# Polynomial attention: the weight-value products spread between the projections, half a step later

### What does this kernel compute?

```python
# x: (64, 64, 256), float32; xn = layernorm(x)
q = proj(Wq) * (D ** -0.5)
k = proj(Wk)
v = proj(Wv)
s = jnp.einsum('bhqd,bhkd->bhqk', q, k)
attn = 1.0 + s + 0.5 * s * s
attn = jnp.where(causal, attn, 0.0)
o = jnp.einsum('bhqk,bhkd->bhqd', attn, v)
z = jnp.sum(attn, axis=-1, keepdims=True) + EPS
y = (o / z).transpose(0, 2, 1, 3).reshape(b, t, dim)
x = x + y @ Wo.T
```

### Which lines change?

`attended` of a tile is called one group at a time with projections, transposes and output products between the groups. The first tile's products run in the second half of the step (the last group at its end), the second tile's in the first half of the next step; transposes and output products follow half a step later too. `keys_or_queries` does one half (6 matmuls) a call, queries before keys. `w` gets a buffer for each tile of a pair. VectorE's and ScalarE's programs are reordered to fit. The matmuls are the same ones, and as many.

```diff
--- before.py
+++ after.py
@@ -580,7 +580,7 @@
         q2 = ph.sb("q2", [P, 2, 2, KC, 2, 2, P], F32R)
         v = ph.sb("v", [P, 2, 2, H, D1])
         square = ph.sb("square", [P, 2, 4, P])
-        w = ph.sb("w", [P, 4, 4, P])
+        w = ph.sb("w", [P, 2, 4, 4, P])
         z, rz = ph.sb("z", [P, 2, H]), ph.sb("rz", [P, 2, H])
         y = ph.sb("y", [P, 2, H, D])
         yT = ph.sb("yT", [P, 2, KC, P])
@@ -647,10 +647,10 @@
                                         rz[:, i, :].unsqueeze(2).to_broadcast([P, H, D]), ALU.mult)\
                     .then_inc(y_ready, 1)
 
-            def weighted(t, u):
+            def weighted(t, i, u):
                 dve.wait_ge(square_ready, 4 * t + u + 1)
-                wait(dve, pv_done, 4 * (t - 1) + u + 1)
-                nc.vector.scalar_tensor_tensor(w[:, u, :, :], square[:, u % 2, :, :], 1.0,
+                wait(dve, pv_done, 4 * (t - 2) + u + 1)
+                nc.vector.scalar_tensor_tensor(w[:, i, u, :, :], square[:, u % 2, :, :], 1.0,
                                                mask[:, :].unsqueeze(1).to_broadcast([P, 4, P]),
                                                ALU.add, ALU.mult).then_inc(w_ready, 1)
 
@@ -682,22 +682,14 @@
             def step(s, par):
                 p, a, e = s - 1, s - 2, s - 3
                 pp = 1 - par
-                if live(e, NP):
-                    normalised_heads(2 * e + 1, 1)
                 if live(p, NP):
                     dve.wait_ge(xT_high, p + 1)
                     nc.vector.tensor_tensor(xT[:, 1, :, :], ps_a[:, :].rearrange("p (k t) -> p k t", k=KC),
                                             xT[:, 0, :, :], ALU.subtract).then_inc(xT_ready, 1)
-                for u in range(4):
-                    if live(a, NP):
-                        weighted(2 * a, u)
-                    if u == 2 and live(e, NP):
-                        added(2 * e + 1, 1)
+                if live(a, NP):
+                    for u in range(4):
+                        weighted(2 * a, 0, u)
                 if live(p, NP):
-                    dve.wait_ge(k_high, p + 1)
-                    nc.vector.tensor_tensor(k2[:, pp, 1, :, :, :],
-                                            ps_b[:, :].rearrange("p (k i t) -> p k i t", k=KC, i=2),
-                                            k2[:, pp, 0, :, :, :], ALU.subtract).then_inc(k_ready, 1)
                     dve.wait_ge(q_high, p + 1)
                     for g in range(KC):
                         for h2 in range(2):
@@ -706,18 +698,28 @@
                                 .rearrange("p (i t) -> p i t", i=2), in_pair[:, h2:h2 + 1],
                                 q2[:, pp, 0, g, :, h2, :], ALU.mult, ALU.subtract)
                     ins.then_inc(q_ready, 1)
+                if live(e, NP):
+                    added(2 * e, 0)
+                    normalised_heads(2 * e + 1, 1)
+                if live(p, NP):
+                    dve.wait_ge(k_high, p + 1)
+                    nc.vector.tensor_tensor(k2[:, pp, 1, :, :, :],
+                                            ps_b[:, :].rearrange("p (k i t) -> p k i t", k=KC, i=2),
+                                            k2[:, pp, 0, :, :, :], ALU.subtract).then_inc(k_ready, 1)
                 if live(s, NP):
                     statistics(s, par)
                 if live(a, NP):
+                    for u in range(2):
+                        weighted(2 * a + 1, 1, u)
+                if live(s, NP):
+                    normalise(s, par)
+                if live(a, NP):
+                    for u in (2, 3):
+                        weighted(2 * a + 1, 1, u)
+                if live(e, NP):
+                    added(2 * e + 1, 1)
+                if live(a, NP):
                     normalised_heads(2 * a, 0)
-                    for u in range(4):
-                        weighted(2 * a + 1, u)
-                        if u == 1 and live(s, NP):
-                            normalise(s, par)
-                        if u == 2:
-                            added(2 * a, 0)
-                elif live(s, NP):
-                    normalise(s, par)
             tile_steps(dve, step, n=NP, lag=3)
 
         @block.scalar
@@ -748,12 +750,8 @@
                     if live(a, NP):
                         squared(2 * a, u)
                     if u == 1 and live(e, NP):
-                        heads_out(2 * e + 1, 1)
+                        heads_out(2 * e, 0)
                 if live(p, NP):
-                    act.wait_ge(k_done, p + 1)
-                    nc.scalar.activation(k2[:, pp, 0, :, :, :],
-                                         ps_b[:, :].rearrange("p (k i t) -> p k i t", k=KC, i=2), ACT.Copy)\
-                        .then_inc(k_high, 1)
                     act.wait_ge(q_done, p + 1)
                     for g in range(KC):
                         for h2 in range(2):
@@ -762,11 +760,15 @@
                                                        .rearrange("p (i t) -> p i t", i=2), ACT.Copy,
                                                        scale=in_pair[:, h2:h2 + 1])
                     ins.then_inc(q_high, 1)
+                    act.wait_ge(k_done, p + 1)
+                    nc.scalar.activation(k2[:, pp, 0, :, :, :],
+                                         ps_b[:, :].rearrange("p (k i t) -> p k i t", k=KC, i=2), ACT.Copy)\
+                        .then_inc(k_high, 1)
                 for u in range(4):
                     if live(a, NP):
                         squared(2 * a + 1, u)
-                        if u == 1:
-                            heads_out(2 * a, 0)
+                    if u == 1 and live(e, NP):
+                        heads_out(2 * e + 1, 1)
                 if live(p, NP):
                     act.wait_ge(v_done, p + 1)
                     for i in range(2):
@@ -800,7 +802,7 @@
                 for g in range(KC):
                     for h2 in range(2):
                         h = 8 * g + 2 * u + h2
-                        mm = nc.tensor.matmul(ps_o[i][:, h * D1:(h + 1) * D1], w[:, u, 2 * g + h2, :],
+                        mm = nc.tensor.matmul(ps_o[i][:, h * D1:(h + 1) * D1], w[:, i, u, 2 * g + h2, :],
                                               v[:, ap, i, h, :], start=True, stop=True)
                 mm.then_inc(pv_done, 1)
 
@@ -819,12 +821,11 @@
                                           start=(k == 0), stop=(k == KC - 1))
                 mm.then_inc(o_done, 1)
 
-            def keys_or_queries(ps, first):
-                for g in range(KC):
-                    for n, (k, (x, z)) in enumerate((k, xz) for k in range(KC) for xz in THREE_PASSES):
-                        mm = nc.tensor.matmul(ps[:, g * 2 * P:(g + 1) * 2 * P],
-                                              wqkv2[:, x, k, first + g * P:first + (g + 1) * P], xT[:, z, k, :],
-                                              start=(n == 0), stop=(n == 3 * KC - 1))
+            def keys_or_queries(ps, first, g):
+                for n, (k, (x, z)) in enumerate((k, xz) for k in range(KC) for xz in THREE_PASSES):
+                    mm = nc.tensor.matmul(ps[:, g * 2 * P:(g + 1) * 2 * P],
+                                          wqkv2[:, x, k, first + g * P:first + (g + 1) * P], xT[:, z, k, :],
+                                          start=(n == 0), stop=(n == 3 * KC - 1))
                 return mm
 
             def values(i):
@@ -839,7 +840,7 @@
 
             def step(s, par):
                 p, a, e = s - 1, s - 2, s - 3
-                pp, ap = 1 - par, par
+                pp, ap, ep = 1 - par, par, 1 - par
                 if live(p, NP):
                     pe.wait_ge(xn_ready, p + 1)
                     wait(pe, q_ready, p)
@@ -851,30 +852,43 @@
                 if live(a, NP):
                     scores(a, 2 * a, 0, ap)
                 if live(e, NP):
-                    heads_transposed(2 * e + 1, 1)
+                    attended(2 * e + 1, 1, 0, ep)
                 if live(p, NP):
                     pe.wait_ge(xT_ready, p + 1)
+                    keys_or_queries(ps_a, 0, 0)
+                if live(e, NP):
+                    heads_transposed(2 * e, 0)
+                    attended(2 * e + 1, 1, 1, ep)
+                if live(p, NP):
+                    keys_or_queries(ps_a, 0, 1).then_inc(q_done, 1)
+                if live(e, NP):
+                    attended(2 * e + 1, 1, 2, ep)
+                if live(p, NP):
                     wait(pe, v_ready, p)
-                    keys_or_queries(ps_b, E).then_inc(k_done, 1)
+                    keys_or_queries(ps_b, E, 0)
                 if live(e, NP):
-                    projected_heads(2 * e + 1, 1)
+                    projected_heads(2 * e, 0)
+                    attended(2 * e + 1, 1, 3, ep)
                 if live(p, NP):
-                    keys_or_queries(ps_a, 0).then_inc(q_done, 1)
+                    keys_or_queries(ps_b, E, 1).then_inc(k_done, 1)
                 if live(a, NP):
```

(15 more changed lines are left out.)

### What did one profiled run look like?

How to read it: one execution, slowest core, us unless ns; L and a number is a source line. 1 busy time by engine, 2 the same in 40 slices (tenths; PEclk the granted TensorE clock), 3 DMA queues, 4 the chain that set the end, 5 groups by cost and what they waited for, 6 DMA issues and landing times. The chain is left out here.

```text
span 3056.6 us, 53637 instructions
## 1 busy us (share of the span) xinstructions
PE 2634.9 (86%) x15674; PEld 2059.3 (67%) x15687; DVE 1635.3 (54%) x5365; ACT 1090.0 (36%) x2422; POOL 1049.3 (34%) x1187
## 2 busy tenths in 40 slices
PE   4999999999969998529999999968879999957774
PEld 4999999999969997415555555546657888833332
DVE  3666666666646554652233333326555555557773
ACT  2555555555524442001112222211115555534442
POOL 3444555555300000227600000027744444313564
PEclk9999999999967776569999999985559999979996
DMA  3000000000070000135322222236640000000001
GB/s 136 22 21 21 21 21 21 21 21 21 1 262 1 0 0 10 52 131 192 137 68 76 77 77 77 78 125 221 225 147 1 0 0 0 0 28 1 1 0 55
DMA packets 110897, 180.88 MB, mean 59 GB/s; under 512 B 13665, under 2 KB 86370, under 8 KB 109410
## 3 DMA queue, kind: packets, MB, share of 16 engines
q1 hardware_dynamic: 75058, 114.79, 11.1%
q0 software_dynamic: 12288, 33.57, 3.0%
q10 hardware_dynamic: 23472, 31.54, 3.0%
HBM read 116.93 MB, written 62.91 MB: 59 GB/s over the span
## 5 line engine op out<-in xcount | busy, mean ns | idle before, releaser
L405 ACT ACTIVATE xa_prob<-xa_neg_s,xa_neg_max 128x256 f32<-128x256 f32 x512 | 232.9, 502 | 272.1 <-DVE xa_neg_max L298 272.1
L1618 PE MATMUL ex_ps_h<-moew_w,ex_xT 128*128 x576 | 286.2, 619 | 20.5 <-DVE ex_xT L1676 9.7
L254 POOL TENSOR_TENSOR xa_qz<-xa_q,g_head_mask 128x512 fp32r<-128x512 f32 x256 | 266.3, 1075 | 108.9 <-DVE xa_q L361 108.9
L298 DVE CUSTOM_DVE_ANT_0 xa_neg_s<-xa_ps_s,xa_mask 128x256 f32<-128x256 f32 x512 | 196.9, 422 | 174.8 <-PE xa_ps_s L445 173.9
L472 PEld LDWEIGHTS xa_ps_o<-xa_v,xa_probT 128*128 128x128 f32 x2048 | 259.4, 193 | 12.3 <-ACT xa_probT L412 3.9
L472 PE MATMUL xa_ps_o<-xa_v,xa_probT 128*128 128x34 f32 x2048 | 254.5, 269 | 1.7 <-ACT xa_probT L412 1.4
L445 PE MATMUL xa_ps_s<-xa_kT,xa_qz 128*128 128x256 f32 x1536 | 246.3, 296 | 1.8 <-POOL xa_qz L254 1.8
L1671 DVE TENSOR_TENSOR ex_g<-ex_act_g,ex_ps_h 128x256 f32<-128x256 f32 x144 | 60.7, 422 | 309.9 <-ACT ex_act_g L1651 309.9
L998 DVE CUSTOM_DVE_ANT_0 sa_neg_s<-sa_ps_s,sa_mask 128x128 f32<-128x128 f32 x512 | 117.8, 286 | 170.5 <-PE sa_ps_s L1114 170.1
L445 PEld LDWEIGHTS xa_ps_s<-xa_kT,xa_qz 128*128 128x128 f32 x1536 | 199.5, 190 | 2.0 <-issue 2.0
L412 ACT ACTIVATE xa_probT<-xa_ps_t 128x512 f32<-128x512 f32 x256 | 151.3, 591 | 138.9 <-PE xa_ps_t L456 138.7
(11 more groups left out here) (285 smaller groups left out, 5735.4 us busy)
## 6 DMA issues: line engine op xcount, KB each, us to landing
expert_rows<-sa_zero SPq DMA_DIRECT2D x12, 1536.0 KB, 14.5
ex_xg<-expert_rows SPq DMA_DIRECT2D x144, 128.0 KB, 2.0
expert_outs<-ex_y ACTq DMA_DIRECT2D x144, 128.0 KB, 1.7
xa_ctxT<-in_ctxT_dram SPq DMA_DIRECT2D x32, 512.0 KB, 3.4
xb_ctxT<-in_ctxT_dram SPq DMA_DIRECT2D x32, 512.0 KB, 4.9
xb_ctx_rows<-in_ctx_rows_dram SPq DMA_DIRECT2D x32, 512.0 KB, 3.6
moew_w<-in_moe_w_dram ACTq DMA_DIRECT2D x8, 1024.0 KB, 5.5
g_x<-in_x_dram SPq DMA_DIRECT2D x4, 1024.0 KB, 9.9
```

Source lines behind the costliest of these rows:

```text
L254: ins = nc.gpsimd.tensor_tensor(qz[:, pp, part, g, b, :].rearrange("p (h t) -> p h t", h=HG), q2[:, pp, part, g, b * T:(b + 1) * T].unsque ...
L298: ins = nc.vector.tensor_tensor_reduce(neg_s[:, u % 2, i, :], ps_s[u % 2][:, i * S:(i + 1) * S], mask[:, u // 4, :], -1.0, 3e38, ALU.add, ...
L405: ins = nc.scalar.activation(prob[:, u % 2, i, :], neg_s[:, u % 2, i, :], ACT.Exp, bias=neg_max[:, u % 2, i:i + 1], scale=-1.0)
L1618: mm = nc.tensor.matmul(ps_h[1 - par][:, :], xT[:, 1 - par, k, :], c.w1[:, own, k, :], start=(k == 0), stop=(k == KC - 1))
```

### How fast was the old version?

| | before |
|---|---|
| time, median of 3 | 3068.27 us |
| the profiled execution: time / span | 3058.43 / 3056.6 us |
| mean granted TensorE clock | 0.886 of full |
| PE (matmul) busy | 2634.9 us, 86% |
| PEld (weight load) busy | 2059.3 us, 67% |
| DVE busy | 1635.3 us, 54% |
| ACT busy | 1090.0 us, 36% |

### What did the forecast say?

TensorE's pace at a lowered clock was taken to bound the steady attention; 3.4 us less in about 15 steps gave 50 us, less 12 us deducted, so 3030 us, range 3013 to 3056.

### Did it help?

New time over old: 0.9783, so faster.

| | before | after |
|---|---|---|
| time, median | 3067.76 us (3065.03 to 3068.76) | 3001.40 us (2997.02 to 3003.00) |
| ratio after / before | | 0.9783, 95% interval 0.9766 to 0.9800 |
| span of the profiled execution | 3056.6 us | 2998.1 us |
| mean granted TensorE clock, whole program | 0.886 | 0.903 |
| PE busy | 2634.9 us | 2587.2 us |

The gain is 66 us by the medians. The two profiled spans differ by 58.5 us: the profiled execution of before was a quick one, 3058.43 us where its timed runs begin at 3065.03. It was quick outside the attention, which the change does not touch: the rest of the program took 2708.0 us in it and 2715.1 us in the profiled execution of after.

What follows compares the result with a forecast made beforehand.

Steps and rivals of the forecast that it cites:

- what bounds the stage: Steady polynomial attention: TensorE, busy 19.47 of 19.94 us a step, sets the time; its granted clock is only 0.77 to 0.79.
- the clock falls around the blocks: Blocks of 32 weight-value records lower TensorE's clock: one took 4.61 us, its last part at 1.2 GHz, another 3.64 at 2.4.
- The step at full clock: Steady attention step with products spread and the clock at or near 2.4 GHz: 16.5 us against 19.94.
- the wait for the normalised heads: TensorE's wait before the transpose, 0.47 us, leaves the path because half a step now follows the last product.
- the 12 us taken off: Deduction from the gain for remaining clock falls, new waits on VectorE's longer order and a longer drain: 12 us.
- The sum: Attention steps at full clock: 3.4 us less in each of about 15 steps, or 50 us.
- the step before: Length of a steady attention step in the kernel before, taken as 19.94 us.
- the first two steps: Start of the attention, counted among about 15 steps that each get 3.4 us shorter.
- The way that I had named to the other side: Spreading thins every attention stretch, clock falls longer: mean 0.74, step 21.3 us, program about 3089 us; slower given 0.07.

### Why the gain was there and larger than forecast

**Main cause: TensorE's granted clock.** In the steady part of the attention the clock was 0.78 before and is 1.00 after, with the same matmuls; a step went from 20.38 to 16.21 us. What lowered it were the blocks of 16 float32 products of 17 columns each (32 records in the profile), which stream little beside their weight loads: PEld, the weight load, is busy for 3.49 of the 3.49 us of such a block at full clock. Two runs show it. With the order, the blocks and the waits of before left alone and each product only streaming its columns three times, the clock was 0.97, a step 17.60 us and the program 3009.26 us against 3065.89. With the change kept but the products put back into blocks, one addition of VectorE moved forward, and no idle gap on TensorE in the steady part, the clock was 0.83, a step 19.31 us and the program 3044.87 us. The step splits by that last run: 1.07 of 4.17 us come with the delay and the new order of the engines (no waits, a little more clock), 3.10 with the spreading. Which property of the blocks the chip reacts to is not shown: with two wide unread matmuls ahead of each four products in the blocks the clock was only 0.80 and 0.81, though these add more columns than the wider products do.

**Right: what bounds the stage.** I said that TensorE's pace sets the time and that the clock falls around the blocks. PE is now busy for all of the 210.77 us of the steady part. In this case's windows of a microsecond the clock has two levels, 0.50 and 1.00; a window between them holds both. The Trainium skill, TensorE: Matmul & The Clock Gate, section "What's actually happening", says that the clock depends on how busy TensorE has lately been, with levels of 1.2 and 2.4 GHz; the two levels agree with it. With the products put back into blocks the clock fell from 1.00 towards 0.50 inside a microsecond (0.56 in it, 0.50 in the next) in which PE and PEld were both busy throughout, in a stretch of 180 us without any gap. The Trainium skill, TensorE: Matmul & The Clock Gate, section "HAM oscillation — how this bites in real kernels", explains falls by idle gaps; this fall had none.

**Right: the step at full clock.** I estimated 16.5 us from the parts that had run at 1.00; it is 16.21 us.

**Right: the wait for the normalised heads goes.** It was 0.46 to 0.76 us the seven times that it stands in the 13 steady steps; after the change TensorE waits for nothing in the steady part. It is a small part of the gain: with the blocks put back and no waits the program gained 21 us of the 66, and 10.8 of these came in the first two steps.

**Wrong: the 12 us taken off.** The sum gave 50 us, and I took off 12 for falls of the clock that stay, new waits and a longer drain (the steps behind the last projections, where the pipeline runs empty), so 38 us and 3030 us. Nothing of it was left to pay. The steady clock is 1.00 in every stretch, no new wait stands in the steady part, and the drain takes 47.75 us against 48.59, though 39 more records are in it, since its clock is 0.71 instead of 0.61. The delay alone does lengthen it, to 51.61 us with the products in blocks; the spreading gives that back. No row had stood behind the 12 us.

**Wrong: the step before was sized from one step.** I took 19.94 us from a single step. The 13 steps of before are uneven, from 19.59 to 22.00 us, since the clock does not fall at the same places in each; their mean over 13 is 20.38 us. That is 0.44 us a step or 5.7 us. The better step after gives another 3.8 us (0.29 x 13).

**Wrong: the first two steps were counted like the others.** They give 10.6 us, where two steps at 3.4 us would be 6.9. They ran at 0.69 of the clock before and at 0.81 after, and 38 records moved out of them into the drain. This gain is the delay's and not the spreading's: with the products in blocks and the delay kept they took 24.25 us, against 24.45 after and 35.01 before.

Together the attention is 65.6 us shorter: 54.2 us in 13 steps, 10.6 at the start, 0.8 in the drain. The prediction's deduction, its step of before, its step of after and its first two steps account for 25 of the 28 us between 38 and 66; the drain, rounding in the sum and what lies outside the attention are the rest. The range ended 12 us above what was measured. The way that I had named to the other side, that spreading makes every stretch equally thin, did not happen: groups of 8 records between 6 matmuls of 256 columns held 1.00, and so did groups of 16 (3007.65 us, a step 16.26 us).

### What carries over to other kernels?

Read the granted clock by stage, and then by the microsecond, before counting work: a PE that is 98% busy at 0.78 of its clock has more to give than all its waits. Matmuls that are bound by their weight loads and stream few columns can pull the clock down, as these did, though the engine never rests, so mix them with wide ones in short groups (here groups of four and of eight products held the clock and blocks of 16 did not; between these nothing was run). Where the order can't be changed, more columns streamed in each product can do it: here that cost 0.03 us a block and gave back 57 us. Filler matmuls that lengthen the thin stretch may not pay: in the order of before they cost 25 us. The two remedies were not run together. With the wider products in the order of before the drain went from 48.6 us at 0.61 of the clock to 35.5 us at 0.95, and after the change it still takes 47.75 us at 0.71, so there may be more to gain in it. The row is that of the wider products:

```profile
1123.35:1158.80 35.45, 31.54 (x296) 27.70 (x295) 18.98 (x41) 13.93 (x29) 0.00 (x0) 0.95 0.01 2
```

And take a step's length as a mean over many steps, above all where the clock moves.

### What did the runs show of the hardware that was not expected?

- The clock falls on a fully busy TensorE: with the products in blocks and no gap, from 1.00 to 0.50 with PE and PEld at 1.00 busy, 11 records a microsecond before and 6 after. The busy share of the profile does not foretell it.
- A float32 product of 51 columns takes hardly longer than one of 17 in a block: 3.67 against 3.64 us for 16 of them. The Trainium skill, TensorE: Matmul & The Clock Gate, section "Step-by-step: what each phase is for", says that the next tile's weights load while this tile's matmul runs; the trace agrees, PEld is busy for 3.54 and PE for 3.60 of the 3.60 us from the start of a block with 51 columns to the next work:

```profile
1077.21:1080.81 3.60, 3.60 (x35) 3.54 (x33) 2.33 (x6) 1.56 (x4) 0.00 (x0) 1.00 0.00 0
```

- Two float32r matmuls of 240 columns ahead of each four products left the clock at 0.80 and 0.81 over the 13 steady steps, while wider float32 products brought it to 0.98. What the chip weighs that makes this difference stays open.
